# Two routed expert layers: results scattered to token order tile by tile instead of gathered by token

### Which function is being tuned?

```python
# second block (L1_ffn): silu(x w1) * (x w3), then w2, without biases
scores = jax.nn.softmax(x @ gate_w.T, axis=-1)
top_scores, sel = jax.lax.top_k(scores, K)                  # K = 2
...
he = jax.nn.silu(xm @ w1[e]) * (xm @ w3[e])
out = out + he @ w2[e]
...
# third block (L2_ffn): the same form with biases and normalized weights
probs = probs * mask
probs = probs / (probs.sum(axis=-1, keepdims=True) + 1e-09)
g = jnp.einsum('nd,edf->nef', xf, gate_w) + gate_b
u = jnp.einsum('nd,edf->nef', xf, up_w) + up_b
h = jax.nn.silu(g) * u
expert_out = jnp.einsum('nef,efd->ned', h, down_w) + down_b
y = jnp.einsum('ne,ned->nd', probs, expert_out)
```

### What does the change do?

The blocks form one group: one routing over 32 blocks, 71 tiles. A row in the slots is two words longer and carries where its token's first result belongs, and its own slot number. Per batch VectorE works out from these words the row in token order for each result (`aim`; rows that hold no token go to places of their own), and GpSimd scatters each tile's results there with one indirect DMA. At the end SP loads each chunk's results with a plain DMA; ScalarE weighs the first row of a token, VectorE weighs the second and adds, and TensorE only transposes. Both layers have slots of their own, which are zeroed in the first block.

```diff
@@ -223,9 +223,8 @@
     NM = len(maxima)
 
     plan = {i: [] for i in range(-1, UNITS * NS + 8)}
-    plan[-1] += [("proj", 0, 1), ("proj", 0, 0), ("values", 0, 0), ("logits", 0, 0), ("logits", 1, 0), ("first", 0, 0),
-                 ("first", 1, 0), ("second", 0, 0), ("count", 0, 0), ("second", 1, 0), ("count", 1, 0), ("place", 0, 0),
-                 ("owner", 0, 0), ("place", 1, 0), ("owner", 1, 0)]
+    plan[-1] += [("proj", 0, 1), ("proj", 0, 0), ("values", 0, 0), ("logits", 0, 0), ("first", 0, 0),
+                 ("second", 0, 0), ("count", 0, 0), ("place", 0, 0), ("owner", 0, 0)]
     for u in range(UNITS):
         b = u // QUADS
...
@@ -1164,11 +1163,13 @@
                 nc.vector.tensor_tensor(parts[:, :, 2], rest[:], parts[:, :, 1], ALU.subtract).then_inc(parted, 1)
 
 
-GROUPS = [(0, 24), (24, 32)]
+GROUPS = [(0, 32)]
 XTR = 3
+XROW = D + 2
 TILES = [2 * (hi - lo) + EXPERTS - 1 for lo, hi in GROUPS]
 FIRST = [sum(TILES[:g]) for g in range(len(GROUPS) + 1)]
 TT = FIRST[-1]
+ROWS_AT = TT * P + 1
 WALL = 2 * HID + 2 * D + 4
 
...
-        self.xt = s.sb("xt", [P, XTR, 4, P])
+        self.xt = s.sb("xt", [P, XTR, 4, XROW])
+        self.ids, self.tags = s.sb("ids", [P, NBLK]), s.sb("tags", [P, NBLK, 2])
+        self.loads.append((self.ids[:], c["moe_ids"]))
+        self.tagged = s.sem("tagged")
...
+    def pool_tags(self, pool):
+        pool.wait_ge(self.slots_ready, 1)
+        self.nc.gpsimd.tensor_copy(self.tags[:, :, 0], self.ids[:]).then_inc(self.tagged, 1)
+        self.nc.gpsimd.tensor_copy(self.tags[:, :, 1], self.slots_f[:, :, 0]).then_inc(self.tagged, 1)
+
     def pool_scatter(self, i, k, pool):
-        g = [hi for lo, hi in GROUPS].index(next(hi for lo, hi in GROUPS if i < hi))
         n = i // 4
-        if i in (GROUPS[g][0],) and k == 0:
-            pool.wait_ge(self.slots_ready, g + 1)
+        if i == 0 and k == 0:
+            self.pool_tags(pool)
         if i % 4 == 0 and k == 0:
+            pool.wait_ge(self.tagged, n + 2)
+            if n >= XTR:
+                pool.wait_ge(self.unit_sent[n - XTR], 128)
+            self.nc.gpsimd.tensor_copy(self.xt[:, n % XTR, :, D:XROW], self.tags[:, 4 * n:4 * n + 4]).then_inc(self.tagged, 1)
             pool.wait_ge(self.xt_copied, n + 1)
+            pool.wait_ge(self.tagged, n + 3)
         self.nc.gpsimd.indirect_dma_start(
-            out=self.slots_x[g], out_offset=bass.IndirectOffsetOnAxis(ap=self.slots[:, i, k:k + 1], axis=0),
+            out=self.slots_x, out_offset=bass.IndirectOffsetOnAxis(ap=self.slots[:, i, k:k + 1], axis=0),
             in_=self.xt[:, n % XTR, i % 4], in_offset=None).then_inc(self.unit_sent[n], 16)
...
+    batches = [(t, min(QB, TT - t)) for t in range(0, TT, QB)]
...
+    sent = [16 * sum(n for t, n in batches[b % YR:b + 1:YR]) for b in range(NBT)]
...
-                    for unit in range(GROUPS[g][0] // 4, GROUPS[g][1] // 4):
-                        sp.wait_ge(routed.unit_sent[unit], 128)
+                    t, n = batches[b]
                     if b >= XR:
                         sp.wait_ge(xT_full, b - XR + 1)
-                    sp.dma_start(xin[:, b % XR, 0:n], slots_x[g][(t - FIRST[g]) * P:(t - FIRST[g] + n) * P].rearrange(
+                        sp.wait_ge(dest_step, 4 * (b - XR + 1))
+                    sp.dma_start(xin[:, b % XR, 0:n], slots_x[t * P:(t + n) * P].rearrange(
                         "(t p) d -> p t d", p=P)).then_inc(loaded[b % XR], 16)
 
+                def fetch_rows(n):
+                    sp.dma_start(yg[:, 4 * n:4 * n + 4], rows_y[ROWS_AT + 8 * n * P:ROWS_AT + 8 * (n + 1) * P].rearrange(
+                        "(i p k) d -> p i k d", p=P, k=2)).then_inc(gathered[n], 16)
+
+                for unit in range(NCH):
+                    sp.wait_ge(routed.unit_sent[unit], 128)
+                sp.dma_start(sidx[:], c["moe_sidx"]).then_inc(sidx_in, 16)
                 for b in range(NBT):
                     load(b)
                     if biased and b == 1:
                         sp.dma_start(b2[:], w["b2"].broadcast_to([P, EXPERTS * D])).then_inc(bias_in, 16)
+                for r in range(YR):
+                    sp.wait_ge(stored[r], max(sent[r::YR]))
+                for n in range(NCH):
+                    fetch_rows(n)
...
-                    pe.wait_ge(gated_done, n + 1)
-                    if n >= 1:
-                        pe.wait_ge(added, n)
+                    pe.wait_ge(both_done, n + 1)
+                    if n >= 2:
+                        pe.wait_ge(added, n - 1)
                     for j in range(4):
-                        for k in range(2):
-                            mm = nc.tensor.matmul(comb_ps[:, j], gated[:, 2 * j + k], ident[:], start=k == 0, stop=k == 1)
+                        mm = nc.tensor.transpose(comb(n)[:, j], both[:, n % 2, j], ident[:])
                     mm.then_inc(comb_full, 1)
...
-                def store(b):
-                    g, t, n = batches[b]
-                    act.wait_ge(y_copied, b + 1)
-                    act.dma_start(slots_y[g][(t - FIRST[g]) * P:(t - FIRST[g] + n) * P].rearrange("(t p) d -> p t d", p=P),
-                                  y[:, b % 3, 0:n]).then_inc(stored[b % 3], 16)
+                def weigh(n):
+                    act.wait_ge(gathered[n], 16)
+                    if n >= 2:
+                        act.wait_ge(both_done, n - 1)
+                    for j in range(4):
+                        i = 4 * n + j
+                        ins = nc.scalar.activation(gated[:, n % 2, j], yg[:, i, 0], ACT.Copy, scale=gates[:, i, 0:1])
+                    ins.then_inc(gated_done, 1)
...
-                for g, (lo, hi) in enumerate(GROUPS):
-                    for r in range(3):
-                        pool.wait_ge(stored[r], 16 * len([b for b in range(last_batch[g] + 1) if b % 3 == r]))
-                    for i in range(lo, hi):
-                        for k in range(2):
-                            nc.gpsimd.indirect_dma_start(
-                                out=yg[:, i, k], out_offset=None, in_=slots_y[g],
-                                in_offset=bass.IndirectOffsetOnAxis(ap=slots[:, i, k:k + 1], axis=0)
-                                ).then_inc(gathered[i // 4], 16)
+                for b, (t, n) in enumerate(batches):
+                    pool.wait_ge(y_copied, b + 1)
+                    pool.wait_ge(dest_step, 4 * b + 4)
+                    for k in range(n):
+                        nc.gpsimd.indirect_dma_start(
+                            out=rows_y, out_offset=bass.IndirectOffsetOnAxis(ap=dest[:, b % DR, k:k + 1], axis=0),
+                            in_=y[:, b % YR, k], in_offset=None).then_inc(stored[b % YR], 16)
...
-                def weigh(n):
-                    dve.wait_ge(gathered[n], 128)
-                    if n >= 1:
-                        dve.wait_ge(comb_full, n)
-                    for j in range(8):
-                        i, k = 4 * n + j // 2, j % 2
-                        ins = nc.vector.tensor_scalar(gated[:, j], yg[:, i, k], gates[:, i, k:k + 1], None, ALU.mult)
-                    ins.then_inc(gated_done, 1)
+                def aim(b):
+                    t, n = batches[b]
+                    here = xin[:, b % XR, 0:n]
+                    dve.wait_ge(loaded[b % XR], 16 * (b // XR + 1))
+                    nc.vector.tensor_tensor(other[:, b % DR, 0:n], here[:, :, D + 1], sidx[:, t:t + n],
+                                            ALU.not_equal).then_inc(dest_step, 1)
+                    nc.vector.tensor_tensor(row[:, b % DR, 0:n], here[:, :, D], sidx[:, t:t + n],
+                                            ALU.max).then_inc(dest_step, 1)
+                    dve.wait_ge(dest_step, 4 * b + 2)
+                    nc.vector.tensor_tensor(dest_f[:, b % DR, 0:n], row[:, b % DR, 0:n], other[:, b % DR, 0:n],
+                                            ALU.add).then_inc(dest_step, 1)
+                    dve.wait_ge(dest_step, 4 * b + 3)
+                    nc.vector.tensor_copy(dest[:, b % DR, 0:n], dest_f[:, b % DR, 0:n]).then_inc(dest_step, 1)
+
+                def join(n):
+                    dve.wait_ge(gated_done, n + 1)
+                    if n >= 2:
+                        dve.wait_ge(comb_full, n - 1)
+                    for j in range(4):
+                        i = 4 * n + j
+                        ins = nc.vector.scalar_tensor_tensor(out=both[:, n % 2, j], in0=yg[:, i, 1],
+                                                             scalar=gates[:, i, 1:2], in1=gated[:, n % 2, j],
+                                                             op0=ALU.mult, op1=ALU.add)
+                    ins.then_inc(both_done, 1)
...
-                add_at = {}
+                dve.wait_ge(sidx_in, 16)
+                aim(0)
                 for t in range(TT):
                     mix(t)
                     b = batch_of[t]
-                    if place_of[t] == 1 and b + 1 < NBT:
```

(113 more changed lines are left out.)

### What does the profiler show before the change?

How to read it: one execution, slowest core, us unless ns; L and a number is a source line. 1 busy time by engine, 2 the same in 40 slices (tenths; PEclk the granted TensorE clock), 3 DMA queues, 4 the chain that set the end, 5 groups by cost and what they waited for, 6 DMA issues and landing times. The chain is left out here.

```text
span 2887.1 us, 50993 instructions
## 1 busy us (share of the span) xinstructions
PE 2251.4 (78%) x18608; PEld 1465.8 (51%) x18608; DVE 1865.2 (65%) x3027; ACT 1336.0 (46%) x3123; POOL 1219.3 (42%) x1109
## 2 busy tenths in 40 slices
PE   5776788879688879847788877888587778767886
PEld 4665455563355654512222222278465557656664
DVE  5997777743677743477766677534257645438993
ACT  1111688853588863315555556666112357411211
POOL 3663666620466640112333332302524620639990
PEclk8998999979899979958986889899689989878996
DMA  1001200000100000112111021122200222200000
GB/s 38 1 1 43 63 2 2 2 9 0 34 2 2 1 9 0 51 34 67 38 38 56 23 74 31 57 77 79 85 23 14 77 71 66 72 23 1 1 1 30
DMA packets 88080, 93.51 MB, mean 32 GB/s; under 512 B 14204, under 2 KB 69662, under 8 KB 86814
## 3 DMA queue, kind: packets, MB, share of 16 engines
q1 hardware_dynamic: 59038, 63.30, 7.5%
q0 software_dynamic: 8192, 16.79, 2.0%
q10 hardware_dynamic: 20608, 10.23, 1.2%
HBM read 51.48 MB, written 38.40 MB: 31 GB/s over the span
## 5 line engine op out<-in xcount | busy, mean ns | idle before, releaser
L545 ACT ACTIVATE a_pr<-a_st 128x512 f32<-128x512 f32 (+1 forms) x512 | 267.0, 576 | 239.3 <-PE a_st L433 237.7
L672 DVE TENSOR_REDUCE a_tops<-a_ab 128x8 f32<-128x1024 f32 (+1 forms) x240 | 262.3, 1146 | 135.5 <-PE a_ab L332 132.1
L883 PE MATMUL a_ct_ps<-a_ident,a_pv 128*128 128x128 f32 x2048 | 259.5, 288 | 83.0 <-DVE a_pv L1009 83.0
L883 PEld LDWEIGHTS a_ct_ps<-a_ident,a_pv 128*128 128x128 f32 x2048 | 247.9, 201 | 112.4 <-DVE a_pv L1009 110.8
L2337 ACT ACTIVATE f0w_ex<-f0w_sv_ps,f0w_shift,f0w_rnorm 128x128 f32<-128x128 f32 x512 | 228.3, 467 | 70.0 <-DVE f0w_shift L2487 70.0
L332 PE MATMUL a_ab<-a_kx,a_qx 48*128 48x128 bf16 (+3 forms) x1152 | 162.7, 313 | 103.4 <-DVE a_tops L672 53.7
L433 PE MATMUL a_st<-a_qx,a_kx 51*128 51x512 bf16 (+3 forms) x768 | 204.3, 369 | 3.0 <-ACT a_pr L545 1.5
L616 POOL TENSOR_SCALAR_AFFINE_SELECT a_pr<-a_pr 128x512 f32<-128x512 f32 x128 | 81.2, 635 | 281.9 <-ACT a_pr L545 184.4
L2412 POOL TENSOR_TENSOR f0w_rnorm<-f0w_clipped,f0w_minus_half 128x16 f32<-128x16 f32 x64 | 188.5, 2945 | 22.4 <-DVE f0w_clipped L2447 22.2
L2419 POOL TENSOR_TENSOR f0w_ex<-f0w_ex,f0w_inv 128x512 f32<-128x512 f32 x128 | 133.0, 1039 | 114.4 <-DVE f0w_inv L2496 114.4
L978 POOL TENSOR_TENSOR a_prod<-a_qkv 128x2048 f32<-128x2048 f32 x32 | 144.0, 4504 | 70.9 <-ACT a_qkv L915 70.9
(11 more groups left out here) (362 smaller groups left out, 5552.2 us busy)
## 6 DMA issues: line engine op xcount, KB each, us to landing
a_stacked<-a_part SPq DMA_DIRECT2D x48, 256.0 KB
f_xin<-slots_x SPq DMA_DIRECT2D x36, 256.0 KB, 3.1
slots_y<-f_y ACTq DMA_DIRECT2D x36, 256.0 KB, 2.6
a_kx<-a_stacked SPq DMA_DIRECT2D x32, 192.0 KB, 3.7
a_qx<-a_stacked SPq DMA_DIRECT2D x32, 192.0 KB, 4.7
slots_x<-f0w_zeros SPq DMA_DIRECT2D x1, 3520.0 KB, 14.3
f1r_hall<-in_f_wall SPq DMA_DIRECT2D x1, 3088.0 KB, 10.3
f2r_hall<-in_f_wall SPq DMA_DIRECT2D x1, 3088.0 KB, 11.5
```

The costliest lines, as they stand in the source:

```text
L545: nc.scalar.activation(pr[:, i % PRS, e, at:CH], st[:, n % STB, 0:CH - at], ACT.Exp, scale=SCALE8).then_inc(exp_done, 1)
L672: nc.vector.tensor_reduce(out, ab[:, sl, :, 0:cols].rearrange("p j (a n) -> p j a n", n=P), AX.X, ALU.max).then_inc(ab_read["dve"], 1)
L883: mm = nc.tensor.matmul(ct_ps[:, 0:P], pv[:, i % 2, g].rearrange("p h d -> p (h d)"), ident[:], start=g == 0, stop=g == HEADS - 1)
```

### What were the times without the change?

| what | value |
|---|---|
| time, median of 3 runs (lowest to highest) | 2880.35 us (2870.37 to 2883.27) |
| the profiled execution's own time, and its span | 2888.85 us, 2887.1 us |
| granted TensorE clock, mean over the span | 0.888 |
| busy: PE, DVE, ACT, POOL | 2251.4, 1865.2, 1336.0, 1219.3 us |
| first layer: first load issued, last add begins | 1898.42, 2082.47 us |
| first layer: 64 gathers on GpSimd, first and last start | 1995.6, 2074.4 us |
| second layer: first load issued, last add begins | 2347.98, 2555.38 us |
| second layer: 64 gathers on GpSimd, first and last start | 2468.6, 2547.5 us |
| routing ahead of the narrow attention, VectorE: first operation to the next job | 1217.55, 1243.53 us |

### What did the forecast say?

Between its ends each expert layer was taken as paced by one engine, TensorE in the first and VectorE in the second, with GpSimd's gathers lasting afterwards. Savings of 25 + 16 + 18 + 6 + 6 = 71 us gave 2809 us, range 2786 to 2840.

### Faster or slower?

New time over old: 0.9728, so faster.

| | before | after |
|---|---|---|
| time, median of 4 runs (lowest to highest), us | 2881.81 (2870.37 to 2895.78) | 2801.61 (2797.92 to 2813.82) |
| ratio of the runs, 95% interval | | 0.9728 (0.9696 to 0.976) |
| profiled execution: span, us; granted clock | 2887.1; 0.888 | 2796.2; 0.891 |

What follows compares the result with a forecast made beforehand.

Steps and rivals of the forecast that it cites:

- Tiles of the first layer: First expert layer: 71 tiles instead of 78, no combines inside, at 1.45 us each 103 us, 25 us less.
- Tiles of the second layer: Second expert layer: four small VectorE operations add about 0.75 us per batch, all on the path; 145 us, 16 less.
- Tails: Ends of both expert layers: last scatters, load, eight chunks and last copy about 31 us; 18 and 6 us less.
- Routing ahead of the narrow attention: Before the narrow attention: one chain over 32 blocks instead of two saves about 5 us of 26 us.
- Routing in the second attention: Routing for the second expert layer: the single chain was counted as saving 1 us.
- The larger zeroing: Zeroing of the slots: has the whole window attention to hide in; no time was counted for it.
- The way to the other side: Both expert layers: scatters at 2.6 us of GpSimd would pace them at 185 us each; kernel about 2930 us.

### Why the prediction held, and where its steps missed

The main cause of the measured 80 us: token rows are gathered no longer. That saves time by itself, and it is what makes the single group pay. Before, GpSimd issued 64 gathers per expert layer at 1.25 us each, the first of them only when all tiles of the first group were stored. At the end of the first layer the additions to x came as the gathers let them, 9.96 us apart, and the layer ended 49.2 us (first layer) and 38.9 us (second) after its last mix, VectorE's product of a tile's two hidden parts. Now the results are scattered while TensorE works on the next tiles, and the layer ends 31.6 and 33.2 us after it. With this half of the change alone, the two groups put back, the kernel took 2847.3 us (2881.6 before), 34 us less. The grouping alone, with the gathers kept, made it slower, 2917.0 us, since all 64 gathers then stood behind the tiles and the first layer's tail, from the last mix to the end, was 92.6 us. On top of the scatter the same grouping is worth another 46 us; only the two together give 2801.6 us. What the cheaper combine adds to the scatter's half (8.9 instead of 25.8 us of matmul time in the first layer) was not measured apart.

- Tiles of the first layer, from the first to the last mix, 25 us forecast: measured 128.1 to 102.1 us, 26.0 us. TensorE sets the period of a batch of four tiles, 5.80 us before and after, and the new work of VectorE and GpSimd is hidden: without VectorE's four new operations the layer took the same 141.0 us. With the scatter and 78 tiles they took 113.5 us, so 14.6 us are the combines and their waits, as the prediction read it, and 11.4 us the seven tiles. Right.
- Tiles of the second layer, 16 us forecast: 161.5 to 140.4 us, 21.1 us. That the four small VectorE operations are on the path was right: with the places taken from a table, and so without them, the tiles took 131.0 us. Their size was off: they cost 0.54 us a batch (8.08 against 7.54 us), not 0.75. From the first mix to the last there are 17.4 periods of 8.08 us, not 17.75 of 8.2 us.
- Tails, 18 and 6 us forecast: 17.6 and 5.7 us. That they came out so well is luck in part. The terms written for the first layer, 3.7 us of issue, 2.5 us to land, 3.5 us of load and eight chunks of 2.1 us, add up to 26.5 us, and with the last copy, which ended 1.8 us after the last mix began, to 28.3 us and not to the "about 31" of the forecast. The missing time was there, but in a place the prediction did not name: GpSimd still had the last two batches to issue, seven scatters, so that 10.4 us passed from the end of the last copy to the issue of the loads, where 6.2 us had been counted. The chunks, put at 2.1 us each on VectorE, came 1.65 us apart, but ScalarE's first weighing (1.3 us) and the last chunk's way through TensorE stood beside them.
- Routing ahead of the narrow attention (the second block's), 5 us forecast: VectorE's chain fell from 26.0 to 18.4 us, 7.6 us. The mechanism was right and the size low.
- Routing in the second attention (between the two expert layers), 1 us counted: the stage fell from 264.8 to 257.0 us. This step missed, and the prediction gave no reason for so small a term. With the grouping alone, gathers kept, the stage took 255.7 us, and with two groups and scattered results 268.3 us, so the gain goes with the grouping and not with the scatter. VectorE was busy 15.2 us less. Some 10 us of that are five operations of 0.22 to 0.32 us that had been stretched to 2.0 to 2.5 us beside GpSimd's; but with these operations moved away from GpSimd's, two groups and gathers kept, the stage still took 262.5 us. How the 7.8 us divide between the fewer operations, the stretched ones and a slightly higher clock stays open.
- The larger zeroing hides in the first block's window attention, as forecast: the stretch up to the routing takes 1217.6 us before and 1216.5 after, although its transfers land in 42.3 instead of 14.3 and 19.1 us.
- The way to the other side, a scatter at 2.6 us of GpSimd's time: it cost 1.27 us, as a gather (1.25 us), and the order of the rows made no difference (1.26 to 1.28 us with places in order).

The forecast terms add up to 71 us, what they measured to 86 us, and nearly all of the rest of the profiled 90.9 us lies in stretches in which the change does next to nothing: 1.0 us up to the routing, 1.8 in the narrow attention, 2.1 behind the second layer. The medians differ by 80 us. So the forecast was low, above all by the second layer's tiles and the second attention, and the profiled pair shows somewhat more than the medians.

By the Trainium skill, SBUF — State Buffer, section "Who interferes with whom", a VectorE instruction with two inputs in SBUF contends with a GpSimd instruction that reads SBUF, and a tensor reduction on this chip does not contend. The trace of before agrees with both: 2.02 to 2.40 us for operations on 128x64 elements beside GpSimd's of 2.35 us, and 0.22 us for the reductions between them.

### What carries over to other kernels?

An indirect transfer that must wait for the whole can be worth turning round: scatter each tile as it comes, with its destination carried in the row, and load plainly at the end. Look at what paces each stage before adding small operations: the same four cost nothing in the layer where TensorE sets the period, and 9.4 us in the one where TensorE waits for VectorE behind them. Splitting work in groups to start gathers early has a price, in padded tiles and in a second chain of small operations, and that price comes back when the gathers go: here 46 us lie between the medians of the scattering kernel with two groups and with one.

### What did the runs show of the hardware that was not expected?

The routing's VectorE operations with two SBUF inputs that began while a GpSimd tensor operation on SBUF ran (2.35 us) ended with it, within 0.2 us: 0.22 to 0.32 us became 2.0 to 2.5 us, five times in the second attention of the kernel before and five times with two groups and scattered results, and never with one group, where none began so. Beside GpSimd's issue of an indirect DMA such an operation was not stretched: in the changed kernel one on 1x497 elements took 0.66 us beside the second routing's scatters, as it had in the first routing without them.

The stretch from the routing to the end of the narrow attention has the same 3748 matmuls in all kernels, and took 645.5 us at a mean granted clock of 0.86, 648.8 at 0.84, 653.1, 654.9 and 655.3 at 0.83 and 659.2 at 0.82. These are single executions of six kernels; the order follows the clock, and the spread of 13.7 us is larger than several of the terms above. The three shortest are the three kernels with one group, so that an effect of the grouping on this stretch is not excluded.
